# Tokenizer of a fused model: mode mixing in two halves inside the block pipeline, and a row-shifted image plane copied by ScalarE

### Which function is being tuned?

```python
h = jnp.concatenate([grid, x], axis=-1) @ P_w + P_b          # grid: the same for every image
h = jnp.transpose(h, (0, 3, 1, 2))
for i in range(nl):                                          # 4 layers
    h_ft = jnp.fft.rfft2(h)
    w_c = spec_wr[i] + 1j * spec_wi[i]
    out_modes = jnp.einsum('bixy,ioxy->boxy', h_ft[:, :, :mx, :my], w_c)   # 16 x 16 modes
    spec = jnp.fft.irfft2(out_modes, s=(H, W))
    conv = lax.conv_general_dilated(h, conv_w[i], (1, 1), 'SAME', dimension_numbers=dn)
    h = leaky(spec + conv + conv_b[i][None, :, None, None])
h = leaky(jnp.transpose(h, (0, 2, 3, 1)) @ Q1_w + Q1_b)
out = (h @ Q2_w + Q2_b)[..., 0]
```

### What does the change do?

- A layer's mixing is done for images 0 to 31 and 32 to 63 apart, with matmuls of 32 columns in place of 64. The first half of the next layer is mixed in groups 10 and 11, the second in groups 2 and 3 of the layer itself, one part in each of blocks 4 to 7. The loops over layers become one loop over 64 groups.
- `along_h` moves from block 5 to block 7 of a group.
- In layer 0 the grid's part enters the same matmul (54 rows instead of 27), so the image loads double; `cmap` is gone, and ScalarE adds the bias in every layer.
- In layers 1 to 3 the DMA of the third plane brings one row of eight, and ScalarE copies the other seven from the second plane.

```diff
+        def mixing(m):
+            l, g = layer(m), m % NG
+            if g in (2, 3):
+                return l, 1, 4 * (g - 2)
+            if g in (10, 11) and l + 1 < LAYERS:
+                return l + 1, 0, 4 * (g - 10)
+            return None
...
-                        sp.dma_start(img[9 * dy:9 * dy + 9, B % RING], d["x27"][g, :, :, rows, :]).then_inc(img_in[B % RING], 16)
+                        sp.dma_start(img[18 * dy:18 * dy + 18, B % RING], d["x18"][g, :, :, rows, :]).then_inc(img_in[B % RING], 16)
+                    elif dy == 2:
+                        sp.dma_start(img[64:96, B % RING, :, 7, :],
+                                     acts[(l - 1) % 2, g, :, 8 * b + 9, :].rearrange("(s c) w -> c s w", s=4)
+                                     ).then_inc(img_in[B % RING], 16)
...
-                    for j in range(8):
-                        for mh in range(2):
-                            rows = slice(64 * mh, 64 * mh + 64)
-                            mm = pe.matmul(banks[mh][rows, 64 * j:64 * j + 64], wall[rows, :, 8 * q + j], fall[rows, :, 8 * q + j],
-                                           start=True, stop=True, skip_group_check=True)
...
+                for j in range(16):
                     for mh in range(2):
...
+                        rows = slice(64 * mh, 64 * mh + 64)
+                        mm = pe.matmul(banks[mh][rows, 32 * j:32 * j + 32], wall[rows, :, 16 * q + j],
+                                       fall[rows, 32 * u:32 * u + 32, 16 * q + j],
+                                       start=True, stop=True, skip_group_check=True)
+                mm.then_inc(mix_done, 1)
...
+                pe.wait_ge(img_in[B % RING], 48 * (B // RING + 1))
+                if l >= 1:
+                    pe.wait_ge(plane_ready, B - NB * NG + 1)
...
-                            if b == 5 and back:
-                                along_h(n - 1)
...
+                    if b == 7 and 1 <= m <= FORWARD:
+                        along_h(n - 1)
+                    if b >= 4 and mixing(m):
+                        l, u, q = mixing(m)
+                        mix(l, u, q + b - 4, pz, ("pz0", "pz1"))
...
+            def lower_plane(B):
+                act.wait_ge(img_in[B % RING], 48 * (B // RING + 1))
+                act.activation(img[64:96, B % RING, :, 0:7, :], img[32:64, B % RING, :, 1:8, :], ACT.Copy).then_inc(plane_ready, 1)
...
+                    if NB * NG <= B + 2 < NB * GROUPS:
+                        lower_plane(B + 2)
```

More of the change, by code:

```diff
@@ L211, in build_tokenizer @@
         flat = lambda x: x.rearrange("p a b -> p (a b)")
-        cmap = flat(wall[:, 32:64, :])
-        hout = [flat(wall[0:4, 32 * u:32 * u + 32, :]) for u in range(2)]
+        hout = [flat(fall[32 * u:32 * u + 4, 0:32, :]) for u in range(2)]
         tiles = [anew[:], zt[:].rearrange("p a b c -> p (a b c)")]
@@ L227, in build_tokenizer @@
         stored, line_out, mode_out, h_in = gp_sems[0:4], gp_sems[4:6], gp_sems[6:8], gp_sems[8:10]
-        line_in, mode_in = sem("line_in"), sem("mode_in")
-        wall_in, w_neg = sem("wall_in"), sem("w_neg")
+        line_in, mode_in = sem("line_in"), [sem(f"mode_in{u}") for u in range(2)]
+        wall_in, w_neg = [sem(f"wall_in{u}") for u in range(2)], sem("w_neg")
         mix_done, mix_kept = sem("mix_done"), [sem(f"mix_kept{u}") for u in range(2)]
@@ L278, in load_modes @@
             def load_modes(l, g):
-                i = NG * l + g
+                i, u = NG * l + g, half_of(g)
                 sp.wait_ge(mode_out[i % 2], 16 * (i // 2 + 1))
                 if l >= 1:
-                    for u in range(2):
-                        sp.wait_ge(mixed_out[u], 64 * l)
+                    sp.wait_ge(mixed_out[u], 64 * l)
                 for k in range(4):
@@ L287, in load_modes, with load_wall, store_mixed @@
                                  modes[4 * g:4 * g + 4, :, 2 * (k % 2) + k // 2, :].rearrange("s i m -> i s m")
-                                 ).then_inc(mode_in, 16)
-            def load_wall(l, c2):
-                for mh in range(2):
[L292 to L304, removed]
+                                 ).then_inc(mode_in[u], 16)
+            def load_wall(l, k):
+                c2, c, mh = ((0, 1), (0, 0), (1, 0), (1, 1))[k // 2] + (k % 2,)
+                if l >= 1:
+                    sp.wait_ge(mix_done, 16 * l)
+                p0 = 64 * mh + 32 * c
+                sp.dma_start(wall[p0:p0 + 32, 32 * c2:32 * c2 + 32, :],
+                             (d["wr"] if c == c2 else d["wi"])[l, :, :, 128 * mh:128 * mh + 128]
+                             ).then_inc(wall_in[0 if k < 2 else 1], 16)
+            def store_mixed(l, u):
+                for x in range(2):
+                    sp.wait_ge(mix_kept[x], 16 * l + 8 * u + 8)
+                samples = slice(32 * u, 32 * u + 32)
+                for k in range(4):
+                    sp.dma_start(mixed[samples, :, 2 * (k % 2) + k // 2, :].rearrange("s o m -> o s m"),
+                                 fall[32 * k:32 * k + 32, samples, :]).then_inc(mixed_out[u], 16)
             def load_d2(m):
                 l, g = layer(m), m % NG
-                sp.wait_ge(mixed_out[0 if g < 2 else 1], 64 * (l + 1))
+                sp.wait_ge(mixed_out[half_of(m)], 64 * (l + 1))
                 if m >= 2:
@@ L318, in _ @@
             sp.dma_start(H[64:96, :, :], d["txt"]).then_inc(txt_in, 16)
-            for c2 in range(2):
-                load_wall(0, c2)
+            for k in range(8):
+                load_wall(0, k)
             sp.wait_ge(pad_zero, 1)
@@ L326, in _ @@
                                  ).then_inc(border_out, 16)
+            for B in range(AHEAD):
+                load_img(B)
             for n in range(2):
@@ L330, in _ @@
                 load_modes(0, g)
[L331 to L368, removed]
@@ new lines, in _ @@
+            store_mixed(0, 0)
+            load_d2(0)
+            load_d2(1)
+            for m in range(GROUPS):
+                l, g = layer(m), m % NG
+                for b in range(NB):
+                    B = NB * m + b
+                    if B + AHEAD < NB * GROUPS:
+                        load_img(B + AHEAD)
+                    if b == 0 and g == 4:
+                        store_mixed(l, 1)
+                    if b == 0 and g == 12 and l + 1 < LAYERS:
+                        store_mixed(l + 1, 0)
+                    if b == 2 and 2 <= m < FORWARD + 2:
+                        load_modes(layer(m - 2) + 1, (m - 2) % NG)
+                    if b == 3 and 1 <= m < FORWARD + 1:
+                        load_lines(unit(m - 1))
+                    if b in (0, 4) and 4 <= g < 8 and l + 1 < LAYERS:
+                        load_wall(l + 1, 2 * (g - 4) + b // 4)
+                    if b == 5 and m + 2 < GROUPS:
+                        load_d2(m + 2)
@@ L404, in reorder, with hand_over @@
                 e.then_inc(og_ready, 1)
+            def hand_over(g):
+                pool.wait_ge(q2_ready, NB * (g + 1))
+                for s in range(4):
+                    pool.dma_start(H[0:64, 4 * g + s, :],
+                                   hout[g % 2][s:s + 1, :].rearrange("p (h w) -> p h w", w=64)).then_inc(h_in[g % 2], 16)
             for n in range(2):
@@ L410, in _ @@
                 store_modes(i)
-            for m in range(FORWARD):
-                if first_in_layer(m):
-                    reorder(m)
+            reorder(0)
+            for m in range(GROUPS):
                 for b in range(NB):
-                    if b == 0 and not first_in_layer(m + 1):
+                    if b == 0 and m + 1 < GROUPS:
                         reorder(m + 1)
                     B, n = NB * m + b, unit(m)
-                    if b == 1 and not first_in_layer(m):
+                    if b == 1 and 1 <= m <= FORWARD:
                         store_line(n - 1, 3)
[L420 to L424, removed]
-                        store_modes(NG + m - 1)
[L426 to L437, removed]
+                    if m < FORWARD:
+                        if b in (3, 5, 7):
+                            store_line(n, b // 2 - 1)
+                        if b % 2 == 1:
+                            store_acts(B)
+                    if b == 7 and 1 <= m <= FORWARD:
+                        store_modes(NG + m - 1)
+                if m >= FORWARD + 1:
+                    hand_over(m - FORWARD - 1)
+            hand_over(NG - 1)
         @block.tensor
@@ L477, in along_h, with mix @@
                 mm.then_inc(f_done, 1)
[L479 to L484, removed]
-                    for mh in range(2):
-                        take(names[mh], mix_kept[mh], 16 * l + q + 1)
-                    for j in range(8):
-                        for mh in range(2):
-                            rows = slice(64 * mh, 64 * mh + 64)
-                            mm = pe.matmul(banks[mh][rows, 64 * j:64 * j + 64], wall[rows, :, 8 * q + j], fall[rows, :, 8 * q + j],
```

(258 more changed lines are left out.)

40 lines of the change are left out of this document (22 added, 18 removed).

### Where does the old version spend its time?

The page is one execution under the profiler, slowest core; times in us unless marked ns, Lnnn a source line. Parts: engine busy times, 40 slices in busy tenths (PEclk is TensorE's granted clock), DMA queues, the critical chain, the costliest instruction groups (busy, mean ns, idle before and its releaser), DMA issues. The chain is left out here.

```text
span 10381.2 us, 166364 instructions
## 1 busy us (share of the span) xinstructions
PE 9334.9 (90%) x61004; PEld 5486.8 (53%) x61004; DVE 5266.0 (51%) x13243; ACT 4309.0 (42%) x8257; POOL 1327.8 (13%) x1748
## 2 busy tenths in 40 slices
PE   6887999799799898768789875999999999999998
PEld 3554444444444365334655564566666666666665
DVE  1443222222233365545322497777777777777764
ACT  1111122222233375434432222555555555555554
POOL 0110111011000023301000021111111111111110
PEclk6886999799799999768975587999999999999998
DMA  5665999699666502201000001444434343444342
GB/s 133 162 155 130 220 240 235 158 229 239 152 142 139 109 2 61 47 23 36 6 4 0 2 2 44 115 111 106 113 104 113 104 114 103 112 106 113 105 112 70
DMA packets 787061, 1108.38 MB, mean 107 GB/s; under 512 B 130484, under 2 KB 556756, under 8 KB 769362
## 3 DMA queue, kind: packets, MB, share of 16 engines
q1 hardware_dynamic: 735474, 927.20, 37.6%
q0 software_dynamic: 50816, 170.95, 4.9%
HBM read 754.61 MB, written 191.10 MB: 91 GB/s over the span
## 5 line engine op out<-in xcount | busy, mean ns | idle before, releaser
L2638 PE MATMUL pk_kv<-pk_wt,pk_table 128*128 128x384 f32 x8192 | 2978.5, 485 | 0.0
L3031 DVE SCALAR_TENSOR_TENSOR pk_wt<-pk_sc,pk_ex 128x768 f32<-128x768 f32 x2048 | 1956.3, 956 | 1092.2 <-ACT pk_ex L2804 1078.1
L2804 ACT ACTIVATE pk_ex<-pk_sc,pk_shift 128x768 f32<-128x768 f32 x2048 | 1837.9, 901 | 1096.4 <-PE pk_sc L2626 1096.4
L2638 PEld LDWEIGHTS pk_kv<-pk_wt,pk_table 128*128 128x128 f32 x8192 | 1493.0, 189 | 686.2
L535 PE MATMUL ft_pa<-ft_img,ft_conv_w 96*32 96x504 f32 (+1 forms) x9216 | 1212.8, 618 | 32.5 <-DMA ft_img<-ft_acts_scratch 32.5
L2626 PE MATMUL pk_sc<-pk_stack,pk_sel 96*128 96x384 bf16 x4096 | 1007.9, 327 | 2.4 <-DVE pk_wt L3031 1.3
L663 ACT ACTIVATE ft_vtmp<-ft_pa,ft_conv_b 128x512 f32<-128x512 f32 x384 | 264.0, 687 | 1392.7 <-PE ft_pa L542 1392.7
L2626 PEld LDWEIGHTS pk_sc<-pk_stack,pk_sel 96*128 96x128 bf16 x4096 | 376.2, 99 | 578.0 <-issue 313.6
L788 DVE SCALAR_TENSOR_TENSOR ft_anew<-ft_vtmp 128x512 f32<-128x512 f32 x512 | 356.1, 696 | 600.7 <-ACT ft_vtmp L663 583.8
L535 PEld LDWEIGHTS ft_pa<-ft_img,ft_conv_w 96*32 96x32 f32 x9216 | 295.4, 112 | 631.0 <-issue 626.9
L542 PE MATMUL ft_pa<-ft_inv_w,ft_zt 128*128 128x256 f32 x2048 | 589.8, 412 | 0.0
(11 more groups left out here) (476 smaller groups left out, 13179.9 us busy)
## 6 DMA issues: line engine op xcount, KB each, us to landing
ft_img<-ft_acts_scratch SPq DMA_DIRECT2D x1152, 256.0 KB
pk_table<-in_pk_table_dram SPq DMA_DIRECT2D x128, 2048.0 KB, 8.4
pk_stack<-pk_piece SPq DMA_DIRECT2D x3072, 48.0 KB, 2.2
ft_acts_scratch<-ft_anew POOLq DMA_DIRECT2D x192, 512.0 KB, 6.9
ft_lines_scratch<-ft_y POOLq DMA_DIRECT2D x200, 256.0 KB, 5.0
ft_y<-ft_lines_scratch SPq DMA_DIRECT2D x400, 128.0 KB, 7.3
ft_img<-in_x_dram SPq DMA_DIRECT2D x384, 72.0 KB
f_share<-f_share_scratch SPq DMA_DIRECT2D x32, 768.0 KB, 8.1
```

The source lines that it names most:

```text
L2638: mm = pe.matmul(KV[u][:, 0:TG], table[:, u, 2 * c + k, :], wt[:, g % 3, k, :], start=(c == 0 and k == 0), stop=(c == STEPS - 1 and k == 1))
L2804: act.activation(ex[:, g % 2], SC[g % 2][:, :, 0:TG], ACT.Exp, bias=shift[:]).then_inc(ex_ready, 1)
L3031: dve.scalar_tensor_tensor(wt[:, g % 3], SC[g % 2][:, :, 0:TG], 0.0, ex[:, g % 2], ALU.is_ge, ALU.mult).then_inc(wt_ready, 1)
```

### How fast was the old version?

| what | value |
|---|---|
| median of 3 runs | 10362.24 us (10340.02 to 10370.66) |
| profiled execution, own time | 10382.98 us |
| its span | 10381.2 us |
| busy: TensorE / VectorE / ScalarE / GpSimd | 90% / 51% / 42% / 13% |
| tokenizer, by the TensorE timeline | from the start to 3582 us |

### What did the forecast say?

The prediction took TensorE to bound the kernel, at a low clock between layers and in layer 0. From 10362 us it took 220 (boundaries), 140 (layer 0) and 40 (layers 1 and 2): 9962, with some loss 9975 us, range 9895 to 10110.

### Did it help?

Run time went down by 0.56%.

The changed kernel takes 10307.05 us (median of 5 runs, 10277.43 to 10312.06) against 10358.69 us before: a ratio of 0.9944, interval 0.9928 to 0.9961. It is faster by 52 us, which is clear of the noise but under 2%, so it counts as the same time, to which the prediction gave 0.03. The forecast was 387 us less; its range went from 9895 to 10110.

The account below looks back on a forecast made before the run.

Parts of the forecast that it names:

- Twice as many matmuls of half the columns at full clock I price at the same 36 us.: Mixing at each layer boundary: 16 parts of 2.28 us at half clock, 36 us, would cost the same after the split.
- Boundaries: Three stretches between layers, about 119 us each: mixing stays 36 us, other work becomes 10; 73 us saved each, 220 us.
- Layer 0, 140 us forecast: Layer 0 falls from 702 to 560 us: work at clock 0.95 takes 530 us, transfers with doubled loads near 530.
- The stops for the lines: In layer 0 each group stops about 4 us for `along_h`'s lines; two blocks more of distance should cover it.
- Layers 1 and 2, 20 us each for fewer image bytes: DMA was busy 0.98 of the time there; 29% fewer image bytes save 20 us a layer, 40 us.
- The plane copy: ScalarE's copy of 1792 elements, about 2.1 us a block, fits beside the taps of 2.7 us in layers 1 and 2.
- The rival that it would stall every block: TensorE waits for ScalarE's copy, 1.2 us in each of 384 blocks; costs 460 us, about 10420 us; slower given 0.04.

### Why was the prediction wrong?

The direction was right, the size was not: 387 us were forecast, 52 came. The main cause of the small gain is the price of a mixing matmul inside the loop. It takes its 64 weight columns from places 512 bytes apart, and these loads, not the clock and not the moving columns, set its time. Mixing in two halves doubled their number. With the weight columns side by side, and nothing else changed, a part of the mixing fell from 4.21 to 1.99 us and the kernel from 10307 to 10095 us.

- **"Twice as many matmuls of half the columns at full clock I price at the same 36 us."** This step failed. It priced the 64 parts of the mixing, 16 a layer, at 2.28 us each. A part of the old mixing took that at half clock, and I took the clock for its limit, so that the full clock would pay for the doubling. A part of twice the matmuls took 4.21 us at full and at half clock. With all parts of the four layers that is 8 x 4.09 + 56 x 4.22 = 269 us, where 64 at 2.28 us are 146: 123 us more than priced. With half as many matmuls, each twice as wide, a part took 2.39 us and the kernel 10105 us. The signs stood in the trace before: across the first boundary weight loads were busy 52.6 of TensorE's 57.1 us, and two parts there that ran at a granted clock of 1.00 took 2.27 us like the rest. The Trainium skill, "Perfetto Trace Analysis", section "Identifying the Most-Contended Engine", says to judge TensorE by its share of peak arithmetic and by the busy share of its weight loads, not by the busy share of its matmuls; the parts, with weight loads in 4.15 of 4.20 us, agree.
- **The clock behind the mixing** was not in the sum at all. In layers 1 and 2, one to three parts into a mixing group, the granted clock went from 1.00 to 0.50, and taps of 2.76 us took 5.29. The eight mixing groups there grew by 25.8 us each, 16.9 of them the four parts; that leaves about 9 us each, some 70 us, for the slow clock. Layer 3 bears this out: there the clock stayed at 1.00 through the same parts, and its mixing groups grew by 17.7 us. With neighbouring weight columns the clock over the eight groups was 0.90 to 0.99, in place of 0.77 to 0.86.
- **Boundaries.** Before the mixing is put back, 109 us each were forecast (119 less 10 for the rest of the work). The stops there went so: the last group of a layer with its boundary shrank by 112 to 115 us, three times, 341 us in all. What was put into the loop in their place is what was mis-sized. Layer 3, which gained nothing and took half a mixing, is 40 us longer.
- **Layer 0, 140 us forecast.** With its boundary counted in, it gained 33; without its last group it went from 663 to 743 us. The stops for the lines went as I said (67 us there before, none after), but the doubled image loads brought 110 us of new waits, and the 16 mixing parts that now stand in the layer take 67 us. The granted clock, which I had put at 0.95, stayed at 0.82 over these groups, before and after. I had set the transfers at 530 us beside a layer of 560 and so took them as hidden on average. With half the bytes the waits were 59 us, mostly for the one load in a group that is issued right behind the eight loads of the lines, and the kernel took 10245 us. With the loads of the lines issued by ScalarE they were 31.5 us, but ScalarE's copies came late and the kernel took 10353 us. What makes the rest was not taken apart further.
- **Layers 1 and 2, 20 us each for fewer image bytes.** The second group of each did shrink by 20 us (67.5 to 47.4 and 65.3 to 45.8), but not for that reason: with the third plane loaded whole again the time was the same (10307.45 us) and those groups took 45.8 and 49.1 us. In the trace before, all eight loads of the next layer's weights stood in that group ahead of the image loads in SyncE's order; the change spreads them over four groups. That this is the cause is argued, not tried alone.
- **The plane copy** fitted, as forecast: 1695 ns (2.1 us estimated), 5.7 us of waits in all. The rival that it would stall every block did not come about.

With neighbouring weight columns alone the kernel took 10095 us, inside the range that was given; with half the image bytes in layer 0 as well it took 10032 us, 57 us above the point. (Both give the modes other weights than the model asks for, so they show what the costs were and are no kernels to use.) That the second comes so near is in part luck: layer 0 with its boundary was then 162 us shorter, where 213 had been forecast (140 and 73), layers 1 and 2 with theirs 86 us each, where 93 had been (20 and 73), and 31 us came from the start of the kernel, which the sum did not have.

### What carries over to other kernels?

Before pricing a matmul by its columns or by the clock, look at the weight loads' busy time in the same stretch, and at what the same matmuls took at either granted clock. Here weight loads were as long as the matmuls and a part took the same time at 0.50 and at 1.00: twice as many matmuls of half the columns cost 4.21 us where they had cost 2.28. Full weight loads alone do not say that the clock is without effect: with the columns side by side they were as full at 0.50, and a part went from 3.41 us at 0.50 to 1.99 at 1.00. So lay the weights out side by side first.

Work moved into a dense loop can be paid twice: behind the parts of layers 1 and 2 the granted clock fell to 0.50, and the work after them took up to twice its time. An average DMA share hides single late loads: at a share of 0.74 over layer 0 TensorE still waited 110 us for image loads, mostly for the one issued right behind eight others.

### What did the runs show of the hardware?

- A strided weight load has a price that the clock doesn't touch: 64 records of 64 x 64 weights, float32, 512 bytes apart, took 4.21 us at a granted clock of 1.00 and the same at 0.50; side by side 1.99 us at 1.00 and 3.41 us at 0.50. The moving operand was strided alike in both. The Trainium skill, "Advanced Engine Details and Errata", section "SBUF Cachelines", says that an access pattern that goes to another 16-byte line each time pays a penalty; for the weights these runs agree, with a factor of 2.1 at full clock; the moving operand was not tried side by side.
- TensorE's clock fell while the engine showed no idle time at all: busy 71.2 of 71.2 us over a mixing group of layer 1, yet the slow taps stood at 0.50. With neighbouring weights such groups ran at 0.90 to 0.99. Strided weight loads alone do not bring the fall: in layer 3 the same parts ran at 1.00 throughout. And it came behind `along_h` without any mixing too: at 1077 us, behind an `along_h`, the taps took 4.39 us. What in the mix of work decides was not tried.
- Issuing DMAs takes an engine's time: eight loads issued by ScalarE held it for some 10 us in one group (10.29 us for seven of them), and TensorE waited 61 us in all for ScalarE's copies.
